# A graph layer's score lookups as three accumulating products, and a shorter score chain on VectorE

## The chip, the cores and the metric

The kernel runs on one core of one Trainium2 chip. The metric is the time of one execution on the device, in microseconds (us): the median of three runs of the kernel before is 4015.99 us (4011.62 to 4020.29). One further execution was recorded by the profiler.

## What is computed

N = 12,500 nodes with 256 features; 200,000 edges sorted by their destination, which is drawn as 12500·u², so that low numbers have many edges and high numbers few. Cut to what matters:

```
feat = layernorm(x)
ft   = (feat @ W).reshape(n, 4, 64)             # 4 heads
e    = e_src[src] + e_dst[dst]                  # sums of ft * w_att_src, ft * w_att_dst
e    = where(e >= 0, e, 0.2 * e)
ex   = exp(e - segment_max(e, dst)[dst])
m    = ft[src] * (ex / segment_sum(ex, dst)[dst] * dist)
x    = x + segment_sum(m, dst)
x    = x + experts(layernorm(x))                # router, 2 of 6 experts a node, 3 layers of 256
```

The kernel replaces the maximum of a node by a bound on it, since any common shift of a node's scores leaves the softmax as it is.

## The kernel before

**Stages.** The features stage writes one table row a node to memory: 256 products and 4 source scores (260 floats). The main stage (about 278 to 3172 us) does the edges, the last stage (3185 to 4008 us) the experts, in 103 tiles of 256 chosen (node, expert) slots.

**Main stage.** The edges are cut into 196 groups of 1024, each of 8 tiles of 128 edges; the nodes into 98 blocks of 128. An item is one pair of a group and a block that has edges in it: 294 items in 98 loop passes of three, in the order of the edges. The plan, a line of 16-bit numbers that the kernel computed itself, tells every engine the group, the block and the half flag of an item: 196 items use all 8 tiles, 98 only the first or last 4.

- POOL (`gather`, L975): 8 indirect DMAs a group fetch the table rows of the 1024 sources into a ring of 4 groups (`rows`). Before group g it waits for `slot_free`, which SP gives at L963 when DVE has done the last product (`weighted`) that reads the group four before.
- SP (`spread`, `announce`): broadcasts the group's destination numbers (`drow`, L938), and tells the others when a group has landed (`group_ready`, L944 to L946).
- ACT: `onehot` makes the transposed one-hot `by_node` (node by edge, bf16) in two passes, L1204 and L1207, three items ahead; `exp_item` takes the exponentials.
- PE: `look_up` (L1331), two items ahead, multiplies `by_node` with `look_parts`, which holds for each node 8 numbers (own score and bound for 4 heads) as three bf16 parts: 8 matmuls of 24 columns, one a tile, into `psE`. `sum_up` (L1345) multiplies the edge one-hot `by_edge` with the messages, fp32, 260 columns, 8 or 4 tiles, into `psA`.
- DVE (`item(k)`): for item k+1 the score, for item k the messages. `add_parts` (L1017) sums the three parts, `add_score` (L1024) adds the source scores, `wd` (L1044) multiplies exponentials and distances, `slope_score` is max(0.2z, z) (L1029) and the subtraction of the bound (L1031); then `msg` (L1051), the product that frees the ring's slot; then `fetch` reads the plan's words of item k+2, `add_sums` (L1067) takes PE's sums, and `edge_onehot` (L1008) makes `by_edge` of item k+1 in two instructions of 4 tiles each, full item or half.

After both blocks of a pair are summed, DVE, ACT and PE do the normalization and the router between items (49 times).

**Experts.** POOL gathers 2 x 128 input rows a tile (L1541) and scatters 2 x 128 result rows with addition (L1550); SP loads weights, PE does three layers.

Every matmul in the profile has a weight load of its own (10832 and 10833 in all); a fp32 matmul runs as two passes, each counted.

Of the kernel before, what the change touches and what calls it, by code (L numbers as in the profile page):

```python
# [5 lines left out]
F32 = mybir.dt.float32  # L6
# [20 lines left out]
ROW = D + HEADS  # L27
NX = 6
# [35 lines left out]
assert NG % RING == 0 and NQ * HB == NB and NQ % 2 == 0 and NCH * CI >= NI and EW == 2 * GE and NB % 2 == 0  # L64

# [249 lines left out]
def exact_bounds(nc, K, table, sched):  # L315
# [4 lines left out]
    with ExitStack() as ctx:  # L320
        sb = lambda n, s, d=F32: ctx.enter_context(nc.sbuf_tensor("xb_" + n, s, d))
        rows, drow, idx = sb("rows", [P, GT, ROW]), sb("drow", [P, GE]), sb("idx", [P, GT], I32)
# [46 lines left out]
        def _(pe):  # L369
            far = pe.value_load(K.far_apart[0:1, 0:1], min_val=0, max_val=1)  # L370
            with pe.If(far > 0):
                with pe.Fori(0, NI) as k:
                    pe.wait_ge(gathered, 16 * GT * (k + 1))
                    for j in range(GT):
                        if j:
                            pe.wait_ge(maxed, k * GT + j)
                        for h in range(HEADS):
                            m = nc.tensor.transpose(ps[:, h * P:(h + 1) * P],
                                                    rows[:, j, D + h:D + h + 1].broadcast_to([P, P]), K.ident[:, :])
                        m.then_inc(spread, 1)  # L380
# [42 lines left out]
def edge_tables(nc, edges, K, sched):  # L423
# [3 lines left out]
    with ExitStack() as ctx:  # L427
# [17 lines left out]
        tab_i = sb("tab_i", [1, PLAN], U16)  # L445
# [220 lines left out]
def constants(nc, K, W, att_src, att_dst):  # L666


    with ExitStack() as ctx:
# [30 lines left out]
        def _(dve):  # L700
# [10 lines left out]
            for c in range(2):  # L711
                st.did(nc.vector.tensor_reduce(K.wcat[:, c, D:D + 2 * HEADS],
                                               prod[:, c, :, :].rearrange("p i (h o) -> p (i h) o", h=HEADS),
                                               AX.X, ALU.add))


def features(nc, x, K, table):
# [3 lines left out]
    with ExitStack() as ctx:  # L721
# [3 lines left out]
        rowbuf = [sb(f"rowbuf{h}", [P, HB, ROW]) for h in range(2)]  # L725
# [78 lines left out]
        def _(act):  # L804
            def make_rows(q, h, it, more=True):
# [6 lines left out]
                for u in range(HB):  # L812
# [9 lines left out]
                    nc.scalar.activation(rowbuf[h][:, u, :], psF[k][:, 0:ROW], ACT.Copy).then_inc(row_made, 1)  # L822
                    nc.scalar.activation(K.scores[:, bass.ds(i, 1), :].rearrange("p a b -> p (a b)"),
                                         psF[k][:, D:D + 8], ACT.Copy).then_inc(scored, 1)
# [12 lines left out]
        def _(pe):  # L837
            def multiply(q, h, first=0):
# [11 lines left out]
                for u in range(HB):  # L850
# [8 lines left out]
                    for c in range(2):  # L859
                        m = nc.tensor.matmul(psF[k][:, 0:D + 8], xT[k][:, c * P:(c + 1) * P], K.wcat[:, c, :],  # L860
# [10 lines left out]
def main_stage(nc, K, table, x, sched, ydram, w, out):  # L871
# [3 lines left out]
    with ExitStack() as ctx:  # L875
# [7 lines left out]
        rows = sb("rows", [P, RING, GT, ROW])  # L883
# [6 lines left out]
        e_sum = [sb(f"e_sum{i}", [P, GT, 8]) for i in range(3)]  # L890
# [12 lines left out]
        plan = sb("plan", [1, PLAN], U16)  # L903
        less_base = sb("less_base", [P, NBD])
        look_parts = sb("look_parts", [P, NBD, 24], BF16)
        look_rest = sb("look_rest", [P, NBD, 8])
# [5 lines left out]
        wd = [a[:, 320:320 + GT * HEADS].rearrange("p (j h) -> p j h", h=HEADS) for a in psA]  # L912

# [6 lines left out]
        parts_added, z_added, z_sloped = sem("parts_added"), sem("z_added"), sem("z_sloped")  # L920
# [12 lines left out]
        def _(sp):  # L933
# [22 lines left out]
            regs = [sp.alloc_register(f"sp_rel{i}") for i in range(RING)]  # L956
            with sp.Fori(1, NCH) as c:
                sp.load(regs, plan[0:1, bass.ds(c * RING + REL, RING)])
                rel = [sp.snap(r, min_val=1, max_val=NI + 1) for r in regs]
# [29 lines left out]
        def _(dve):  # L989
            v = nc.vector  # L990
            HALF = GT // 2
            flat = lambda t: t.rearrange("p a n -> p (a n)")
            words = [[dve.alloc_register(f"dve_word{q}{i}") for i in range(4)] for q in range(3)]
            done, ready_pairs, due_pairs = [dve.alloc_register("dve_" + n) for n in ("done", "ready", "due")]

            def fetch(q, k):
                dve.load(words[q], plan[0:1, bass.ds(k * 4 + SUMS_AT, 4)])

            def rows_of(q):
                group = dve.snap(words[q][1], min_val=0, max_val=NG - 1)  # L1000
                return group, rows[:, bass.ds(group % RING, 1), :, :].rearrange("p a j n -> p (a j) n")

            def edge_onehot(q, h):

                block = dve.snap(words[q][2], min_val=0, max_val=NB)
                group = dve.snap(words[q][1], min_val=0, max_val=NG - 1)
                s = slice(h * HALF, (h + 1) * HALF)
# [6 lines left out]
            def add_parts(k, q):  # L1014

                dve.wait_ge(looked_up, k + 1)
                v.tensor_reduce(e_sum[q][:, :, :], psE[q][:, 0:GT * 24].rearrange("p (j n c) -> p j c n", n=3, c=8),  # L1017
                                AX.X, ALU.add).then_inc(parts_added, 1)
# [7 lines left out]
            def slope_score(k, q):  # L1026
                zz = z[q][:, :, :]
                dve.wait_ge(z_added, k + 1)
                v.scalar_tensor_tensor(zz, zz, SLOPE, zz, ALU.mult, ALU.max).then_inc(z_sloped, 1)  # L1029
                dve.wait_ge(z_sloped, k + 1)  # L1030
                v.tensor_tensor(zz, zz, e_sum[q][:, :, HEADS:8], ALU.subtract).then_inc(scored, 1)  # L1031

            def item(k, i):
# [6 lines left out]
                add_parts(k + 1, after)  # L1040
# [5 lines left out]
                slope_score(k + 1, after)  # L1046
                half = dve.snap(words[i][3], min_val=0, max_val=2)
                for case, tiles in ((0, slice(0, GT)), (1, slice(HALF, GT)), (2, slice(0, HALF))):
# [871 lines left out]
```

## Time and profile before

| what | value |
|---|---|
| runs, median (lowest to highest) | 4015.99 us (4011.62 to 4020.29) |
| the profiled execution's own time | 4009.63 us |
| its span, first to last instruction | 4007.9 us |
| mean granted clock of TensorE, share of full speed | 0.782 |
| busy: PE, PEld, DVE | 2348.8, 1845.6, 2040.8 us |
| busy: ACT, POOL | 1508.9, 2148.6 us |
| DMA | 393.52 MB, mean 98 GB/s |

PE is TensorE's matmul and PEld its weight load, which overlap; DVE is VectorE, ACT ScalarE, POOL GpSimd, SP SyncE. A "q" behind an engine's name is its sequencer, which runs the register, branch and semaphore instructions; those are not counted as busy. L12 is line 12 of the kernel. A row's idle time names what ended it ("issue": nothing that the profile shows; "remote": a semaphore whose sender the profile does not name).

### The profile page before, as it was taken

Reading aid. Unit: us, or ns where it says so; the run is one execution under the profiler, and the core shown is the slowest. Engines: PE = TensorE matmul, PEld = TensorE weight load, DVE = VectorE, ACT = ScalarE, POOL = GpSimd, SP = SyncE. Lnnn points to the kernel's source line nnn. Section 1 sums busy time; section 2 is a strip of 40 time slices with the busy share of each in tenths; the row PEclk is TensorE's granted clock in tenths of the full one; section 3 lists DMA queues with packets and bytes.
Section 4 is the critical chain, followed back from the end, with each engine's and each line's share of the span. In section 5 each row is a group of like instructions: output and inputs, shape, how many; then the busy total and the mean of one; then the engine's idle time right before and its main releaser. Section 6 shows DMA issues by size and latency. Waiting matters only on the chain. (4 is left out here: it accounts for less than half of the span.)

```text
span 4007.9 us, 53346 instructions
## 1 busy us (share of the span) xinstructions
PE 2348.8 (59%) x10832; PEld 1845.6 (46%) x10833; DVE 2040.8 (51%) x4705; ACT 1508.9 (38%) x2731; POOL 2148.6 (54%) x2064
## 2 busy tenths in 40 slices
PE   2743444454454455554455655565656489999996
PEld 1632333333333334343344444444435368777774
DVE  4543444354554455555565666666667783223332
ACT  0741222222332333333343434444445345444442
POOL 0026655556555545554555555555545167777775
PEclk9976666676776767677777777777777789999998
DMA  3443333333333333343333333333434324444453
GB/s 107 150 124 104 105 100 100 106 102 103 107 103 101 106 98 98 102 116 96 94 111 102 107 102 107 106 106 104 112 91 116 95 16 75 80 79 81 80 82 52
DMA packets 231865, 393.52 MB, mean 98 GB/s; under 512 B 55846, under 2 KB 148810, under 8 KB 230897
## 3 DMA queue, kind: packets, MB, share of 16 engines
q0 software_dynamic: 114816, 262.31, 27.5%
q1 hardware_dynamic: 77036, 91.35, 8.1%
q10 hardware_dynamic: 39924, 38.86, 2.9%
q8 instruction: 32, 0.52, 0.1%
q14 instruction: 57, 0.47, 0.0%
HBM read 324.55 MB, written 69.21 MB: 98 GB/s over the span
## 5 line engine op out<-in xcount | busy, mean ns | idle before, releaser
L975 POOL DMA_INDIRECT m_rows<-table,src_col x1568 | 1558.2, 994 | 1521.9 <-SPq L963 841.4
L1345 PE MATMUL m_A<-m_msg,m_by_edge 128*128 128x260 f32 x3920 | 1316.9, 499 | 1029.2 <-issue 766.1
L1345 PEld LDWEIGHTS m_A<-m_msg,m_by_edge 128*128 128x128 f32 x3920 | 966.7, 254 | 1305.4 <-issue 1109.1
L1051 DVE TENSOR_TENSOR m_msg<-m_rows,m_A 128x2048 f32<-128x2048 f32 (+1 forms) x294 | 568.1, 1932 | 105.2 <-issue 91.5
L1017 DVE TENSOR_REDUCE m_e_sum<-m_E 128x64 f32<-128x192 f32 x295 | 104.6, 355 | 776.8 <-remote 613.1
L1212 ACT ACTIVATE m_z<-m_z 128x32 f32<-128x32 f32 x295 | 67.7, 230 | 1126.1 <-DVE m_z L1031 803.6
L1204 ACT ACTIVATE m_apart<-m_drow,nid 128x1024 bf16 x297 | 341.3, 1149 | 314.3 <-issue 190.1
L1008 DVE SCALAR_TENSOR_TENSOR m_by_edge<-dst_col,m_less_base,row 128x512 f32<-128x512 f32 x590 | 420.1, 750 | 45.7 <-issue 40.1
L1550 POOL DMA_INDIRECT out<-x_con,x_to_i x206 | 329.3, 1598 | 108.4 <-issue 76.6
L1207 ACT ACTIVATE m_by_node<-m_apart,m_one 128x1024 bf16<-128x1024 bf16 x297 | 341.4, 1150 | 11.7 <-issue 2.0
L1717 DVE TENSOR_TENSOR x_con<-x_X,x_b 128x512 f32<-128x512 f32 x103 | 71.3, 692 | 390.0 <-DMA out<-x_con,x_to_i 360.6
L1541 POOL DMA_INDIRECT x_yr<-ydram,x_from_i x206 | 205.6, 998 | 66.0 <-issue 62.2
L1331 PE MATMUL m_E<-m_look_parts,m_by_node 128*128 x2368 | 118.5, 176 | 207.5 <-issue 178.3
L1331 PEld LDWEIGHTS m_E<-m_look_parts,m_by_node 128*128 128x128 bf16 x2368 | 110.6, 100 | 266.5 <-issue 230.4
L1831 PE MATMUL x_H<-x_yT,x_c 128*128 128x256 f32 x824 | 201.5, 388 | 11.7 <-issue 8.3
L1842 PE MATMUL x_X<-x_c,x_h 128*128 128x256 f32 x824 | 198.1, 384 | 4.1 <-DVEq L1724 2.9
L1776 ACT ACTIVATE x_h<-x_H,x_b 128x256 f32<-128x256 f32 x206 | 86.6, 471 | 299.6 <-PE x_H L1831 287.8
L1831 PE MATMUL x_G<-x_h,x_c 128*128 128x256 f32 x824 | 195.9, 381 | 2.8 <-issue 2.8
L1766 ACT ACTIVATE x_c<-x_w 128x512 f32 x309 | 182.8, 628 | 6.1 <-DVEq L1698 5.1
L1842 PEld LDWEIGHTS x_X<-x_c,x_h 128*128 128x128 f32 x824 | 158.5, 193 | 27.1 <-issue 5.1
L1067 DVE TENSOR_TENSOR m_sums<-m_sums,m_A 128x260 f32 x296 | 124.7, 421 | 90.5 <-issue 77.0
L1831 PEld LDWEIGHTS x_H<-x_yT,x_c 128*128 128x128 f32 x824 | 149.1, 191 | 43.4 <-issue 26.6
(246 smaller groups left out, 2385.8 us busy)
## 6 DMA issues: line engine op xcount, KB each, us to landing
m_drow<-dst_row SPq DMA_DIRECT2D x196, 256.0 KB
m_rows<-table,src_col POOLq DMA_INDIRECT x1568
ydram<-m_y ACTq DMA_DIRECT2D x49, 264.0 KB
table<-f_rowbuf SPq DMA_DIRECT2D x14, 910.0 KB, 5.3
m_xb<-in_x ACTq DMA_DIRECT2D x48, 256.0 KB
out<-m_x ACTq DMA_DIRECT2D x48, 256.0 KB
f_xin<-in_x SPq DMA_DIRECT2D x13, 896.0 KB, 6.9
x_w<-in_L_ffn_expert_w SPq DMA_DIRECT2D x18, 256.0 KB, 5.5
```

What stands on the lines that cost most here:

```text
L975: nc.gpsimd.indirect_dma_start(rows[:, g % RING, j, :], None, table, bass.IndirectOffsetOnAxis(ap=K.src_col[:, g, j:j + 1], axis=0)).then_ ...
L1008: v.scalar_tensor_tensor(by_edge[q][:, s, :], K.dst_col[:, bass.ds(group, 1), s].rearrange("p a j -> p (a j)").unsqueeze(2).broadcast_to([ ...
L1051: v.tensor_tensor(msg[i][:, tiles, 0:D].rearrange("p j (h n) -> p j h n", h=HEADS), rws[:, tiles, 0:D].rearrange("p j (h n) -> p j h n", h ...
L1204: a.activation(apart[i][:, :], drow[:, bass.ds(g % RING, 1), :].rearrange("p a n -> p (a n)"), ACT.Abs, bias=K.nid[:, bass.ds(b, 1)], scal ...
L1207: a.activation(by_node[i][:, :], apart[i][:, :], ACT.Relu, bias=one[:, 0:1], scale=-1.0)\
L1331: m = t.matmul(psE[i][:, 24 * j:24 * j + 24], by_node[i][:, j * P:(j + 1) * P], look_parts[:, bass.ds(b, 1), :].rearrange("p a n -> p (a n)"),
L1345: m = t.matmul(psA[i][:, 0:ROW], by_edge[i][:, j, :], msg[i][:, j, :], start=(j == tiles[0]), stop=(j == tiles[-1]))
L1541: g.indirect_dma_start(yr[t % YR][:, i, :], None, ydram, bass.IndirectOffsetOnAxis(ap=from_i[:, 2 * t + i:2 * t + i + 1], axis=0))\
L1550: g.indirect_dma_start(out, bass.IndirectOffsetOnAxis(ap=to_i[:, 2 * t + i:2 * t + i + 1], axis=0), con[t % CR][:, i, :], None, bounds_che ...
L1766: a.activation(into[t % 2][:, :, :].rearrange("p c n -> p (c n)"), of[:, bass.ds(expert(t), 1), :, :].rearrange("p e c n -> p (e c n)"), A ...
L1831: i = t_.matmul(ps[t % 2][:, m * TILE:(m + 1) * TILE], weight[t % 2][:, c, m * P:(m + 1) * P], of[t % 2][:, c, :], start=(c == 0), stop=(c ...
L1842: m = t_.matmul(psX[t % 2][:, i * D:(i + 1) * D], h2[t % 2][:, c, i * P:(i + 1) * P], c3[t % 2][:, c, :], start=(c == 0), stop=(c == 1))
```

## The change

1. `look_up` issues for each tile three matmuls of 8 columns that accumulate in `psE`, one for each bf16 part, in place of one of 24 columns. `add_parts` and `e_sum` go.
2. The looked-up table holds for each node (0.2·own − bound, own − bound) for the 4 heads, and the node rows in memory are 264 floats wide (`LINE`): 4 columns of 0.2·score stand ahead of the 4 scores. `add_score` is one addition of 64 numbers a partition straight from `psE`; `larger_score` takes the maximum of the two columns. The chain of DVE from lookup to score has 2 instructions in place of 4.
3. `number_in_block` (L1024 after) writes destination minus block base, 8 numbers a partition, to a piece of `psA`; `edge_onehot` is one comparison, in three branches: 8 tiles, or only the 4 that the item uses. PE waits for one count an item.
4. The plan has 32-bit words. Each engine bounds the words that it uses as an index from below by a register maximum after the load.
5. In the experts, POOL's loop gathers `YR` tiles first and then scatters ahead of each gather. The gathers' own wait for `con_made` goes, and the scatter's bound comes from a register set once. The order of the DMAs of POOL is unchanged: eight tiles' gathers, then a scatter and a gather in turn.

```diff
-        rows = sb("rows", [P, RING, GT, ROW])
+        rows = sb("rows", [P, RING, GT, LINE])
...
-            def edge_onehot(q, h):
+            def number_in_block(q):
 
                 block = dve.snap(words[q][2], min_val=0, max_val=NB)
...
-                v.scalar_tensor_tensor(
-                    by_edge[q][:, s, :],
-                    K.dst_col[:, bass.ds(group, 1), s].rearrange("p a j -> p (a j)").unsqueeze(2).broadcast_to([P, HALF, P]),
-                    less_base[:, bass.ds(block, 1)], K.row[:, :].unsqueeze(1).broadcast_to([P, HALF, P]),
-                    ALU.add, ALU.is_equal).then_inc(edge_onehots, 1)
...
+                v.tensor_scalar(in_block[q], K.dst_col[:, bass.ds(group, 1), :].rearrange("p a j -> p (a j)"),
+                                less_base[:, bass.ds(block, 1)], None, ALU.add).then_inc(relative, 1)
+
+            def edge_onehot(k, q):
+
+                half = dve.snap(words[q][3], min_val=0, max_val=2)
+                for case, tiles in CASES:
+                    with dve.If(half == case):
+                        n = tiles.stop - tiles.start
+                        dve.wait_ge(relative, k + 1)
+                        v.tensor_tensor(by_edge[q][:, tiles, :], in_block[q][:, tiles].unsqueeze(2).broadcast_to([P, n, P]),
+                                        K.row[:, :].unsqueeze(1).broadcast_to([P, n, P]), ALU.is_equal)\
+                         .then_inc(edge_onehots, 1)
...
             def add_score(k, q):
                 group, rws = rows_of(q)
                 dve.wait_ge(group_ready, group + 1)
-                dve.wait_ge(parts_added, k + 1)
-                v.tensor_tensor(z[q][:, :, :], e_sum[q][:, :, 0:HEADS], rws[:, :, D:ROW], ALU.add).then_inc(z_added, 1)
...
+                dve.wait_ge(looked_up, k + 1)
+                v.tensor_tensor(e_both[q][:, :, :], e_of(q), rws[:, :, D:LINE], ALU.add).then_inc(both_added, 1)
+
+            def larger_score(k, q):
+                dve.wait_ge(both_added, k + 1)
+                v.tensor_tensor(z[q][:, :, :], e_both[q][:, :, 0:HEADS], e_both[q][:, :, HEADS:8], ALU.max)\
+                 .then_inc(scored, 1)
...
                 fetch((i + 2) % 3, k + 2)
+                number_in_block(after)
                 add_sums(k, before, after)
-                edge_onehot(after, 0)
-                edge_onehot(after, 1)
+                edge_onehot(k + 1, after)
...
                 for j in range(GT):
-                    m = t.matmul(psE[i][:, 24 * j:24 * j + 24], by_node[i][:, j * P:(j + 1) * P],
-                                 look_parts[:, bass.ds(b, 1), :].rearrange("p a n -> p (a n)"),
-                                 start=True, stop=True)
+                    for n in range(3):
+                        m = t.matmul(psE[i][:, 8 * j:8 * j + 8], by_node[i][:, j * P:(j + 1) * P],
+                                     look_parts[:, bass.ds(b, 1), 8 * n:8 * n + 8].rearrange("p a n -> p (a n)"),
+                                     start=(n == 0), stop=(n == 2))
...
-            for t in range(YR - 1):
+            for t in range(YR):
                 gather(t)
             for t in range(NT):
-                if t + YR - 1 < NT:
-                    if t:
-                        pool.wait_ge(con_made, t)
-                    gather(t + YR - 1)
                 scatter(t)
+                if t + YR < NT:
+                    gather(t + YR)
```

DVE, the score chain of one item in the main loop, from the lookup's result to the message product. A row is one instruction with what it waits for; an ISA row is the sequencer's own. Before:

```order
L1017 TENSOR_REDUCE m_e_sum<-m_E 128x64 [waits m_looked_up]
L1000 ISA
L1024 ISA [waits m_parts_added,m_group_ready]
L1024 TENSOR_TENSOR m_z<-m_e_sum,m_rows 128x32
L1044 ISA [waits m_exped]
L1044 TENSOR_TENSOR m_A<-m_msg,dist_col 128x32
L1029 SCALAR_TENSOR_TENSOR m_z<-m_z 128x32 [waits m_z_added]
L1031 TENSOR_TENSOR m_z<-m_z,m_e_sum 128x32 [waits m_z_sloped]
L1049 COMPARE_AND_BRANCH
L1051 ISA [waits m_wd_made]
L1051 TENSOR_TENSOR m_msg<-m_rows,m_A 128x8x256
```

After:

```order
L1044 ISA [waits m_looked_up]
L1044 TENSOR_TENSOR m_e_both<-m_E,m_rows 128x64
L1061 ISA [waits m_exped]
L1061 TENSOR_TENSOR m_A<-m_msg,dist_col 128x32
L1048 TENSOR_TENSOR m_z<-m_e_both 128x32 [waits m_both_added]
L1066 COMPARE_AND_BRANCH
L1068 ISA [waits m_wd_made]
L1068 TENSOR_TENSOR m_msg<-m_rows,m_A 128x8x256
```

The reduction and the subtraction are gone, the scaling became a maximum: two instructions stand ahead of `msg` besides the product of L1044 (L1061 after), and the wait on PE's lookup has moved to the addition.

DVE again, from the message product to the end of the item, where the one-hot is made. Before:

```order
L1056 ISA
L997 TENSOR_LOAD m_plan
L1067 ISA [waits m_added,m_summed]
L1067 TENSOR_TENSOR m_sums<-m_sums,m_A 128x260
L1005 ISA
L1008 SCALAR_TENSOR_TENSOR m_by_edge<-dst_col,m_less_base,row 128x512
L1005 ISA
L1008 REGISTER_ALU
L1008 SCALAR_TENSOR_TENSOR m_by_edge<-dst_col,m_less_base,row 128x512
```

After:

```order
L1073 ISA
L1013 TENSOR_LOAD m_plan
L70 ISA
L1024 REGISTER_ALU
L1024 TENSOR_SCALAR m_A<-dst_col,m_less_base 128x8
L1084 ISA [waits m_added,m_summed]
L1084 TENSOR_TENSOR m_sums<-m_sums,m_A 128x260
L1031 COMPARE_AND_BRANCH
L1034 TENSOR_TENSOR m_by_edge<-m_A,row 128x1024 [waits m_relative]
L1031 UNCONDITIONAL_BRANCH
L1031 COMPARE_AND_BRANCH
L1034 TENSOR_TENSOR m_by_edge<-m_A,row 128x512 [waits m_relative]
```

The two comparisons of 512 became one small addition ahead of the sums and one comparison of 1024 or 512 behind a branch.

PE, the lookup of one item, with the load of its plan words behind it. Before:

```order
L1331 ISA [waits m_node_onehots]
L1331 MATMUL m_E<-m_look_parts,m_by_node 128x24 x8
L1325 ISA
L1325 TENSOR_LOAD m_plan
L1404 ISA
```

After:

```order
L1356 ISA [waits m_node_onehots]
L1356 MATMUL m_E<-m_look_parts,m_by_node 128x8
L1356 ISA
L1356 MATMUL m_E<-m_look_parts,m_by_node 128x8
L1356 ISA
L1356 MATMUL m_E<-m_look_parts,m_by_node 128x8 x22
L1349 ISA
```

Eight matmuls, each with its weight load, became 24.

## Rows read from the trace of the kernel before

**Rows 1.** The page, part 1: span, and busy us xinstructions of each engine.

```profile
span 4007.9 us, 53346 instructions
...
PE 2348.8 (59%) x10832; PEld 1845.6 (46%) x10833; DVE 2040.8 (51%) x4705; ACT 1508.9 (38%) x2731; POOL 2148.6 (54%) x2064
```

**Rows 2.** Busy us by stage (main, experts), granted clock, DMA share, GB/s.

```profile
278.00:3172.00 2894.00, 1500.31 (x6860) 1156.25 (x6860) 1589.56 (x3475) 1013.04 (x1519) 1553.86 (x1564) 0.72 0.37 103
3185.00:4008.00 823.00, 698.32 (x3287) 574.83 (x3287) 311.28 (x738) 379.83 (x853) 588.25 (x482) 0.95 0.45 73
```

**Rows 3.** POOL's waits: us in total, times, longest us.

```profile
POOL m_rows L975 <- SPq L963: 841.4, 114, 16.1
POOL m_rows L975 <- issue: 680.5, 1454, 229.2
```

**Rows 4.** DVE's longest waits, same columns.

```profile
DVE m_e_sum L1017 <- remote: 613.1, 80, 21.9
```

**Rows 5.** Timeline, 613 to 631 us: start, us, engine line op [idle before <-releaser].

```profile
613.06 0.95 POOL L975 DMA_INDIRECT m_rows<-table,src_col  x1 [1.91 <-issue]
...
618.90 0.19 PEld L1345 LDWEIGHTS m_A<-m_msg,m_by_edge 128*128 128x128 f32 x1 [1.67 <-issue]
...
620.32 0.38 PE L1345 MATMUL m_A<-m_msg,m_by_edge 128*128 128x260 f32 x1 [2.26 <-issue]
...
623.20 0.59 PE L1345 MATMUL m_A<-m_msg,m_by_edge 128*128 128x260 f32 x1 [2.49 <-issue]
...
625.58 0.36 DVE L1017 TENSOR_REDUCE m_e_sum<-m_E 128x64 f32<-128x192 f32 x1 [11.13 <-remote]
...
626.22 0.19 DVE L1024 TENSOR_TENSOR m_z<-m_e_sum,m_rows 128x32 f32<-128x32 f32 x1 [0.28 <-DVE m_e_sum L1017]
...
626.57 0.18 DVE L1029 SCALAR_TENSOR_TENSOR m_z<-m_z 128x32 f32<-128x32 f32 x1
626.58 0.41 PE L1331 MATMUL m_E<-m_look_parts,m_by_node 128*128 x8
...
626.78 0.19 DVE L1031 TENSOR_TENSOR m_z<-m_z,m_e_sum 128x32 f32<-128x32 f32 x1
...
627.12 2.29 DVE L1051 TENSOR_TENSOR m_msg<-m_rows,m_A 128x2048 f32<-128x2048 f32 x1
...
629.71 0.95 POOL L975 DMA_INDIRECT m_rows<-table,src_col  x1 [6.87 <-SPq L963]
...
631.02 0.34 DVE L1017 TENSOR_REDUCE m_e_sum<-m_E 128x64 f32<-128x192 f32 x1
```

**Rows 6.** Groups of DVE by form: busy us, mean ns of one, idle before.

```profile
L1008 DVE SCALAR_TENSOR_TENSOR m_by_edge<-dst_col,m_less_base,row 128x512 f32<-128x512 f32 x590 | 420.1, 750 | 45.7 <-issue 40.1 <-remote 3.0 <-DVE m_sums L1067 2.5
...
L1051 DVE TENSOR_TENSOR m_msg<-m_rows,m_A 128x1024 f32<-128x1024 f32 x98 | 119.7, 1222 | 66.9 <-issue 66.9
...
L1717 DVE TENSOR_TENSOR x_con<-x_X,x_b 128x512 f32<-128x512 f32 x103 | 71.3, 692 | 390.0 <-DMA out<-x_con,x_to_i 360.6 <-PE x_X L1842 26.5 <-issue 2.9
...
L1076 DVE TENSOR_SCALAR m_den<-m_sums 128x8 f32 x49 | 9.0, 184 | 48.2 <-issue 47.8 <-DVE m_sums L1067 0.2
```

**Rows 7.** Groups of PE's lookups, same columns.

```profile
L1331 PE MATMUL m_E<-m_look_parts,m_by_node 128*128 x2368 | 118.5, 176 | 207.5 <-issue 178.3 <-ACT m_by_node L1207 28.7
...
L1331 PEld LDWEIGHTS m_E<-m_look_parts,m_by_node 128*128 128x128 bf16 x2368 | 110.6, 100 | 266.5 <-issue 230.4
```

**Rows 8.** Groups of POOL's gathers, main and experts.

```profile
L975 POOL DMA_INDIRECT m_rows<-table,src_col x1568 | 1558.2, 994 | 1521.9 <-SPq L963 841.4 <-issue 680.5
...
L1541 POOL DMA_INDIRECT x_yr<-ydram,x_from_i x206 | 205.6, 998 | 66.0 <-issue 62.2 <-DVEq L1698 3.5 <-DVEq L1724 0.3
```

**Rows 9.** Timeline of POOL in the experts: one tile's two scatters.

```profile
3502.71 1.62 POOL L1550 DMA_INDIRECT out<-x_con,x_to_i  x1 [0.45 <-issue]
3504.64 1.58 POOL L1550 DMA_INDIRECT out<-x_con,x_to_i  x1 [0.30 <-issue]
```

**Rows 10.** The page, part 6: the features' stores, KB each, us to landing.

```profile
table<-f_rowbuf SPq DMA_DIRECT2D x14, 910.0 KB, 5.3
```

More of the change, by code:

```diff
@@ L64, with not_negative @@
 assert NG % RING == 0 and NQ * HB == NB and NQ % 2 == 0 and NCH * CI >= NI and EW == 2 * GE and NB % 2 == 0
+def not_negative(engine, into, word):
+    engine.reg_alu(into, word, 0, ALU.max)
 def identity(nc, ident, done, count):
@@ L724, in features @@
         xn = [sb(f"xn{h}", [P, HB, D]) for h in range(2)]
-        rowbuf = [sb(f"rowbuf{h}", [P, HB, ROW]) for h in range(2)]
+        rowbuf = [sb(f"rowbuf{h}", [P, HB, LINE]) for h in range(2)]
         xT = [sb(f"xT{i}", [P, 2 * P]) for i in range(2)]
@@ L889, in main_stage @@
         z = [sb(f"z{i}", [P, GT, HEADS]) for i in range(3)]
-        e_sum = [sb(f"e_sum{i}", [P, GT, 8]) for i in range(3)]
+        e_both = [sb(f"e_both{i}", [P, GT, 8]) for i in range(3)]
         msg = [sb(f"msg{i}", [P, GT, ROW]) for i in range(3)]
@@ L991, in _ @@
             HALF = GT // 2
+            CASES = ((0, slice(0, GT)), (1, slice(HALF, GT)), (2, slice(0, HALF)))
             flat = lambda t: t.rearrange("p a n -> p (a n)")
             words = [[dve.alloc_register(f"dve_word{q}{i}") for i in range(4)] for q in range(3)]
-            done, ready_pairs, due_pairs = [dve.alloc_register("dve_" + n) for n in ("done", "ready", "due")]
+            groups = [dve.alloc_register(f"dve_group{q}") for q in range(3)]
+            done, ready_pairs, due_pairs, due_word = [dve.alloc_register("dve_" + n) for n in ("done", "ready", "due", "due_word")]
@@ L1045, in item @@
                                 .unsqueeze(2).broadcast_to([P, GT, HEADS]), ALU.mult).then_inc(wd_made, 1)
-                slope_score(k + 1, after)
+                larger_score(k + 1, after)
                 half = dve.snap(words[i][3], min_val=0, max_val=2)
-                for case, tiles in ((0, slice(0, GT)), (1, slice(HALF, GT)), (2, slice(0, HALF))):
+                for case, tiles in CASES:
                     with dve.If(half == case):
@@ L1180, in _ @@
             words = [[act.alloc_register(f"act_word{q}{i}") for i in range(2)] for q in range(3)]
-            done, routed, ready_pairs, due_pairs = [act.alloc_register("act_" + n) for n in ("done", "routed", "ready", "due")]
+            groups = [act.alloc_register(f"act_group{q}") for q in range(3)]
+            done, routed, ready_pairs, due_pairs, due_word = [act.alloc_register("act_" + n) for n in ("done", "routed", "ready", "due", "due_word")]
             def fetch(q, k):
                 act.load(words[q], plan[0:1, bass.ds(k * 2 + NODE_AT, 2)])
+                not_negative(act, groups[q], words[q][0])
             def load_x(pair):
@@ L1194, in onehot @@
             def onehot(k, i, early=False):
[L1197 removed]
+                g = act.snap(groups[i], min_val=0, max_val=NG - 1)
                 b = act.snap(words[i][1], min_val=0, max_val=NB)
@@ L1321, in _ @@
             words = [[pe.alloc_register(f"pe_word{q}{i}") for i in range(2)] for q in range(3)]
-            done, routed, ready_pairs, due_pairs = [pe.alloc_register("pe_" + n) for n in ("done", "routed", "ready", "due")]
+            done, routed, ready_pairs, due_pairs, due_word = [pe.alloc_register("pe_" + n) for n in ("done", "routed", "ready", "due", "due_word")]
             def fetch(q, k):
```

82 lines of the change are left out of this document (44 added, 38 removed).

## The prediction

> **What bounds the kernel now.** I read the busy times first [rows 1]: no engine passes 59% of the span, so no total decides. By stage, the main stage has 2,894 of the 4,008 us, and there POOL is busy 1,554 us and DVE 1,590 [rows 2]: each about half. So each waits for the other. POOL's waits say how often: 114 times, 841.4 us in all, until SP passes on that DVE's message product freed a slot of the ring [rows 3]. A mean wait is 841.4 / 114 = 7.4 us.
>
> Why DVE is late is seen in the timeline [rows 5]. POOL starts a group at 613.06. DVE then does nothing for 11.13 us, until 625.58. PE, which had matmuls ready, issues one at 620.32 and the next at 623.20, with idle time that nothing in the profile explains, and its weight loads come as thinly. Soon after POOL's last gather has ended (its next starts at 629.71 after 6.87 us of idleness, so it ended at 622.84) both run at full speed: reduction 625.58, addition 626.22, `msg` 627.12 to 629.41, and 0.30 us later POOL starts. I call such stretches **stalls**: while gathers run, engines at some point hardly issue any more. On DVE alone the wait before the reduction has this form 80 times, 613.1 us [rows 4]. So a gap of POOL holds the end of a stall, one score chain, one `msg`, and now and then a whole further item.
>
> The experts are another regime: POOL is busy 588 of 823 us and PE 698 [rows 2].
>
> **The change, part by part.** The sum is made against the profiled execution: 4,009.6 us, its span and 1.7 us around it. The median of the runs shown is 6.4 us (0.16%) above it.
>
> *Score chain.* Now 625.58 to 627.12 = 1.54 us from the reduction to `msg` [rows 5]. The reduction goes with all up to the addition: 626.22 − 625.58 = 0.64. One of two dependent instructions on z goes: 626.78 − 626.57 = 0.21. The addition takes 64 numbers instead of 32; it lies between today's addition (0.19) and the reduction of 192 (0.36), and I add 0.07. That is −0.78 us each time the chain lies in a gap of POOL: 114 × 0.78 = **−89 us**. Elsewhere it is hidden under the gathers. Bounds: nothing, if the lookup is late instead, and −89.
>
> *One-hot.* An item has two comparisons, 2 × 0.750 = 1.50 us [rows 6]. After: one of 1,024 (nearest row 1.222) plus the small addition (0.184) = 1.41, or for a half item one of 512 (nearest row 0.692) plus 0.184 = 0.88. It comes after `msg`, so it delays POOL only where a gap holds more than one item. An item at full speed takes 631.02 − 625.58 = 5.44 us [rows 5], so the gaps have room for 841 / 5.44 = 155 items, 41 more than there are gaps; a third of them are half items: 41 × (0.09 × 2/3 + 0.62 / 3) = **−11 us** (0 if no gap holds a second item, 41 × 0.62 = −25 if all of these were half items).
>
> *Lookups on PE.* Eight pairs of weight load and matmul took 0.41 us at full speed [rows 5], 0.051 each (all 2,368 matmuls together keep PE busy 118.5 us, 0.050 each [rows 7]), so 16 more cost 0.82 us an item. In the gap they run beside DVE's chain, two items ahead, and `sum_up` waits for `msg` anyway: cost at nothing. If that cover goes (the lookup is what DVE waits for), it is 114 × 0.82 = +93 us.
>
> *Instructions.* This is the term that speaks against the change. PE issues 16 more matmuls and 16 more weight loads an item, DVE two instructions fewer: +30. How many has an item? The main stage holds 20,278 of the 31,165 instructions on engines [rows 1, 2], 65%; of all 53,346, with the sequencers' own, that share is 34,700, or 118 for each of 294 items. So an item grows by a quarter, to 148. No row says what starts a stall. If it comes after a number of instructions, whichever they are, a stretch of gathers finishes 20% less of the items: of the 294 − 155 = 139 done under gathers, 28 move into the gaps, at 5.44 − 0.78 = 4.7 us each: +131 us. If it comes by time or by gathers alone: 0. In the timeline PE's small pairs run at 0.05 us while a DVE instruction takes 0.2 to 2.3, so I do not take them for full ones, nor for nothing: half, **+66 us**. Both ends stay for the range.
>
> Here a rule bears on the choice. The row shows PE, its weight loads and DVE held at the same time, from inside a run of gathers until shortly after it [rows 5]. The Trainium skill, "NOTIFIC — the notification-queue block", section "Overflow: three behaviours, one of which stalls the engine", says that the block which writes a record for what the engines execute holds its producers back when its own input fills. By that rule every instruction counts alike, and the sum has +131 in place of +66. The trace agrees so far as all engines are held at once; it does not name the cause.
>
> *Wider rows.* The gather of 264 floats took 998 ns, that of 260 took 994 [rows 8]: 4 ns × 1,568 = +6 us where POOL is not waiting, which is over two thirds of the stage: **+4**. The 14 stores of the features grow by 1.5% of 5.3 us [rows 10]: **+1**, with the 4 further columns of the features' products.
>
> *Experts.* POOL's DMA order is unchanged; the removed wait had always been met, since the scatter one tile earlier waits for the same count. What goes is two register instructions a tile: the first scatter of a tile starts 0.45 us after the gather, the second 0.30 after the first [rows 9]. At most 0.15 × 103 = 15 us, at least nothing (DVE and PE may set the pace): **−8**.
>
> *Plan words.* Same number of loads; one register maximum an item on DVE and on ACT, which lies in the idle time of the sequencers: nothing; it is in the counts above.
>
> Sum: −89 − 11 + 66 + 4 + 1 − 8 = −37: 3,972.6, and 6.4 more in terms of the runs' median: **3,979 us**.
>
> **The rivals.**
>
> *Instructions cost their full price* (PE's queue at the lookups, under gathers): −37 + 65 = +28, 4,044 us. It decides once more than 66 + 37 = 103 of the 131 us are paid. For it: the stalls hit PE's queue as well as DVE's [rows 5], and the rule above. Against: nothing shows that a 0.05 us pair weighs as much as any other. With lookups that also lie on the path it reaches up to 4,044 + 93 / 2 = 4,090.
>
> *Instructions cost nothing* (stalls follow the gathers): −37 − 66 = −103, 3,913 us. For it: the stall ends with the gathers.
>
> *DVE is the limit throughout.* Then each item saves 0.78 + 0.09 (full) or 0.78 + 0.62 (half): 196 × 0.87 + 98 × 1.40 = 308 us, 3,700 us. For it: DVE's busy time is the largest of the stage [rows 2]. Against: it is idle 45% of it, and 613 us of stalls do not shrink with its work [rows 4].
>
> *The change leaves the gaps as they are*: the gap's end is set by PE or ACT instead (lookup or `by_node` late), the score chain's gain is lost, and with it most of the rest: about 4,016 us.
>
> **How the numbers follow.** My forecast 0.38, full price 0.32, no price 0.20, DVE throughout 0.04, unchanged 0.06. A measurement of this kernel can tell about 0.2% (8 us) from no change. Forecast: 0.30 faster, 0.05 same, 0.03 slower; full price: 0.02, 0.05, 0.25; no price and DVE: 0.24 faster; unchanged: 0.01, 0.04, 0.01. In all 0.57 faster, 0.14 same, 0.29 slower. The range goes from below the no-price case, 3,890, to 4,080, just short of the full price with late lookups; it leaves out DVE throughout and the two tails. The forecast's own range is 3,930 to 4,025.
>
> **What would show it.** Right: DVE from addition to `msg` near 0.75 us; POOL's waits on SP near 841 − 37 us; PE's busy time up by 100 to 240 us without DVE waiting for the lookup. Full price: the 80 waits of 613 us grow, and POOL's waits rise over 860 us. No price: stalls as before and POOL's waits near 740 us. Wrong would be a DVE that waits for PE's lookups at full speed, or an experts stage that changes by over 15 us.

## The result

The changed kernel is slower: 4093.15 us (median of 8 runs, 4083.23 to 4103.89) against 4014.09 us (8 runs, 4006.29 to 4021.33) of the kernel before, a ratio of 1.0197 with a 95% interval of 1.0177 to 1.0217, or +79 us. The forecast was 3,979 us, so the sign was wrong. In a comparison on another chip, where both were also profiled, the ratio was 1.0193 (1.0157 to 1.0230). The kernel before differs by up to 2% between chips (3,935 to 4,014 us), so ratios below are to its runs on the same chip.

### The profile page after: what moved, and what is told of

It is laid out like the page before. It is cut to its first block and busy times, and to the rows that moved or that the text cites. A ratio compares the mean times of both kernels' runs of the same rounds, so it can differ in the third digit from the quotient of the medians.

```text
span 4086.4 us, 62964 instructions
## 1 busy us (share of the span) xinstructions
PE 2575.6 (63%) x15568; PEld 2001.6 (49%) x15569; DVE 1826.6 (45%) x4118; ACT 1510.9 (37%) x2731; POOL 2096.1 (51%) x2064
## 3 DMA queue, kind: packets, MB, share of 16 engines
q0 software_dynamic: 114816, 265.53, 27.1%
## 5 line engine op out<-in xcount | busy, mean ns | idle before, releaser
L989 POOL DMA_INDIRECT m_rows<-table,src_col x1568 | 1505.5, 960 | 1654.5 <-SPq L977 981.6
L1370 PE MATMUL m_A<-m_msg,m_by_edge 128*128 128x260 f32 x3920 | 1377.6, 503 | 805.5 <-issue 608.5
L1044 DVE TENSOR_TENSOR m_e_both<-m_E,m_rows 128x64 f32<-128x64 f32 x295 | 65.9, 223 | 1370.2 <-remote 1284.6
L1356 PEld LDWEIGHTS m_E<-m_look_parts,m_by_node 128*128 128x128 bf16 x7104 | 248.1, 99 | 375.0 <-issue 340.3
L1356 PE MATMUL m_E<-m_look_parts,m_by_node 128*128 x7104 | 263.2, 167 | 261.3 <-issue 254.4
L1034 DVE TENSOR_TENSOR m_by_edge<-m_A,row 128x1024 f32<-128x1024 f32 (+1 forms) x295 | 307.3, 1042 | 29.3 <-issue 29.2
L1857 PEld LDWEIGHTS x_G<-x_h,x_c 128*128 128x128 f32 x824 | 157.5, 191 | 27.7 <-issue 6.1
```

Of the source, the lines that this page charges most:

```text
L989: nc.gpsimd.indirect_dma_start(rows[:, g % RING, j, :], None, table, bass.IndirectOffsetOnAxis(ap=K.src_col[:, g, j:j + 1], axis=0)).then_ ...
L1034: v.tensor_tensor(by_edge[q][:, tiles, :], in_block[q][:, tiles].unsqueeze(2).broadcast_to([P, n, P]), K.row[:, :].unsqueeze(1).broadcast_ ...
L1356: m = t.matmul(psE[i][:, 8 * j:8 * j + 8], by_node[i][:, j * P:(j + 1) * P], look_parts[:, bass.ds(b, 1), 8 * n:8 * n + 8].rearrange("p a ...
L1370: m = t.matmul(psA[i][:, 0:ROW], by_edge[i][:, j, :], msg[i][:, j, :], start=(j == tiles[0]), stop=(j == tiles[-1]))
L1857: i = t_.matmul(ps[t % 2][:, m * TILE:(m + 1) * TILE], weight[t % 2][:, c, m * P:(m + 1) * P], of[t % 2][:, c, :], start=(c == 0), stop=(c ...
```

## The profile after, beside the rows of before

The page's part 1 for the changed kernel: the span, and busy time with instructions of each engine.

```profile
span 4086.4 us, 62964 instructions
...
PE 2575.6 (63%) x15568; PEld 2001.6 (49%) x15569; DVE 1826.6 (45%) x4118; ACT 1510.9 (37%) x2731; POOL 2096.1 (51%) x2064
```

PE's matmuls rose from 10,832 to 15,568, its busy time by 227 us; DVE's busy time fell by 214 us [rows 1]. The work moved as written. What did not follow is the time: less work on DVE, and a longer span.

The waits of POOL in the changed kernel (us in total, times, longest), and the group of its gathers (busy us, mean ns of one, idle before).

```profile
POOL m_rows L989 <- SPq L977: 981.6, 135, 14.3
POOL m_rows L989 <- issue: 672.9, 1433, 231.0
```

```profile
L989 POOL DMA_INDIRECT m_rows<-table,src_col x1568 | 1505.5, 960 | 1654.5 <-SPq L977 981.6 <-issue 672.9
```

These rows hold nearly the whole result. POOL waits 135 times in place of 114, 981.6 us in place of 841.4 [rows 3]: +140. Its gathers take 960 ns in place of 994, 1,505.5 us in place of 1,558.2 [rows 8]: −53. Its other idle time fell by 8. That makes +80; the two spans differ by 78.5, with some 6 us less in the experts (below). One wait is hardly shorter, 981.6 / 135 = 7.27 us against 7.38: there are 21 more of them.

The timeline of the changed kernel around one such wait (start, us, engine, line, idle before).

```profile
637.47 0.59 PE L1370 MATMUL m_A<-m_msg,m_by_edge 128*128 128x260 f32 x1 [2.26 <-issue]
638.88 0.10 PEld L1356 LDWEIGHTS m_E<-m_look_parts,m_by_node 128*128 128x128 bf16 x1 [2.54 <-issue]
640.27 0.17 PE L1356 MATMUL m_E<-m_look_parts,m_by_node 128*128 x1 [2.21 <-issue]
...
640.97 0.77 PE L1356 MATMUL m_E<-m_look_parts,m_by_node 128*128 x23 [0.54 <-issue]
641.29 0.23 DVE L1044 TENSOR_TENSOR m_e_both<-m_E,m_rows 128x64 f32<-128x64 f32 x1 [16.55 <-remote]
641.52 0.20 DVE L1061 TENSOR_TENSOR m_A<-m_msg,dist_col 128x32 f32<-128x32 f32 x1
641.63 0.19 DVE L1048 TENSOR_TENSOR m_z<-m_e_both 128x32 f32<-128x32 f32 x1
...
641.90 2.29 DVE L1068 TENSOR_TENSOR m_msg<-m_rows,m_A 128x2048 f32<-128x2048 f32 x1
...
644.50 0.95 POOL L989 DMA_INDIRECT m_rows<-table,src_col  x1 [6.46 <-SPq L977]
```

From the addition to `msg` DVE now needs 641.90 − 641.29 = 0.61 us where it needed 1.54 [rows 5], and the 23 remaining products of a lookup take 0.77 us once they run. Both steps are as short as forecast or shorter. But ahead of them the same pattern as before stands: DVE idle for 16.55 us, PE issuing one weight load or product about every 1.4 us (637.47, 638.88, 640.27), now also in the middle of a lookup. POOL's gap was 6.46 us. In the whole run DVE's unexplained wait before its first score instruction more than doubled, from 613.1 us [rows 4] to 1,284.6 (the last line of the next fence), though the span grew by 78.5 only.

The groups of DVE that replace those of [rows 6], and POOL's scatters in the experts.

```profile
L1034 DVE TENSOR_TENSOR m_by_edge<-m_A,row 128x1024 f32<-128x1024 f32 x197 | 240.1, 1219 | 8.2 <-issue 8.2
...
L1034 DVE TENSOR_TENSOR m_by_edge<-m_A,row 128x512 f32<-128x512 f32 x98 | 67.2, 685 | 21.1 <-issue 21.1
L1024 DVE TENSOR_SCALAR m_A<-dst_col,m_less_base 128x8 f32 x295 | 66.0, 224 | 4.4 <-issue 4.4
L1044 DVE TENSOR_TENSOR m_e_both<-m_E,m_rows 128x64 f32<-128x64 f32 x295 | 65.9, 223 | 1370.2 <-remote 1284.6 <-issue 72.0 <-PE m_E L1356 11.2
```

```profile
L1576 POOL DMA_INDIRECT out<-x_con,x_to_i x206 | 329.2, 1598 | 102.4 <-issue 70.1 <-DMA out<-x_con,x_to_i 22.1 <-DVEq L1750 10.2
```

The one-hot takes 1,219 or 685 ns, the small addition 224 (forecast 1,222, 692 and 184). From the first gather of the experts to the end of the span it took 707 us, before 713: the −8 of the experts came as −6.

## The experiments

**The parts, alone.** First the lookup alone in 24 products, with VectorE as before, so that nothing but PE's instructions changes.

```diff
-                    m = t.matmul(psE[i][:, 24 * j:24 * j + 24], by_node[i][:, j * P:(j + 1) * P], ...)
+                    for n in range(3):
+                        m = t.matmul(psE[i][:, 24 * j + 8 * n:24 * j + 8 * n + 8], by_node[i][:, j * P:(j + 1) * P], ...)
```

> The kernel before, with the lookup alone in 24 products of 8 columns (each to its own place in PSUM; VectorE's reduction and all else as before). Theory A (a stall under the gathers sets in after a number of instructions of all engines, so PE's 32 more an item cost): +130 to +190 us, stalls before VectorE's first score instruction grow from 613 us to over 1,000. Rival B (PE's short pairs cost nothing, the slowdown comes from another part of the change): -10 to +25 us, stalls near 613 us.

Measured: 4083.64 against 3940.13 us, 1.0364 (1.0347 to 1.0381): +143 us. POOL's waits and VectorE's in this run:

```profile
POOL m_rows L975 <- SPq L963: 916.5, 131, 14.6
```

```profile
DVE m_e_sum L1017 <- remote: 1009.3, 133, 24.6
```

And PE's idle time before lookup products, here and in the kernel before:

```profile
PE m_E L1332 <- issue: 461.3, 415, 5.3
```

```profile
PE m_E L1331 <- issue: 178.3, 90, 14.7
```

So the added pairs cost, as theory A has it, though one takes PE only 0.03 to 0.05 us at full speed: 415 times PE was idle ahead of one for no reason that the profile shows, in place of 90. VectorE's unexplained wait before its first score instruction went from some 600 to 1,009 us.

Then the other way round: the changed kernel with the lookup of before, a reduction ahead of the addition, and all else as changed.

```diff
-                    for n in range(3):
-                        m = t.matmul(psE[i][:, 8 * j:8 * j + 8], ...
+                    m = t.matmul(psE[i][:, 24 * j:24 * j + 24], ...
...
-                v.tensor_tensor(e_both[q][:, :, :], e_of(q), rws[:, :, D:LINE], ALU.add)...
+                v.tensor_tensor(e_both[q][:, :, :], e_sum[q][:, :, :], rws[:, :, D:LINE], ALU.add)...
```

> The changed kernel, with the lookup put back to 8 products of 24 columns and a reduction ahead of the addition; the two score columns, the maximum, the half one-hot, the wide words, the wide rows and the experts' order stay. Theory A: 60 to 110 us under the kernel before (about 3,930). Rival B: as slow as the changed kernel, +50 to +90 us.

Measured: 4002.35 against 3940.13, 1.0152 (1.0135 to 1.0169): +62 us. Neither theory: without a single added product the rest of the change is a loss on this chip. Repeated on another chip:

> The changed kernel with 8 lookup products of 24 columns and the reduction once more, on another chip if it comes to one: the kernel before took 3,940 us on the chip of the first try and 4,000 to 4,014 us on two others. If that chip only scales all times, again +1.5% (60 us); if the parts' times there were ordinary and only the kernel before was fast, -0.5% to +0.3%.

Measured: 3990.64 against 3935.49, 1.0148 (1.0128 to 1.0168). The loss came again. The row of VectorE's wait in this run:

```profile
DVE m_e_sum L1042 <- remote: 540.9, 74, 18.5
```

Without the added products it is about as long as in the kernel before (613 and 580 us in its two traces).

The half one-hot alone, on the kernel before:

```diff
-                edge_onehot(after, 0)
-                edge_onehot(after, 1)
+                edge_onehot(k + 1, after)
```

with `number_in_block` ahead of `add_sums`, as in the change.

> The kernel before, with the one-hot alone as one small addition and one comparison of 8 or 4 tiles. Theory A: -5 to -30 us (the saving lies mostly under the gathers or behind the message product). Rival B (the comparison out of PSUM disturbs PE): +20 us or more.

Measured: 4033.29 against 3940.13, 1.0225 (1.0207 to 1.0243): +93 us, and once more on the second chip:

> The kernel before with the half one-hot alone once more. If the chip of the first try only scales all times, again +2.2% (90 us); otherwise +0.2% to +0.8%.

Measured: 4032.97 against 3935.49, 1.0249 (1.0230 to 1.0269). POOL's waits and its gathers in that run:

```profile
POOL m_rows L977 <- SPq L965: 916.6, 116, 15.4
```

```profile
L977 POOL DMA_INDIRECT m_rows<-table,src_col x1568 | 1503.7, 959 | 1598.7 <-SPq L965 916.6 <-issue 682.1
```

A part that takes work off VectorE made the kernel slower. POOL's gathers got shorter, 959 ns, and its waits longer, 916.6 us.

How far this carries is open. The chips of these tries are the two on which the kernel before was fastest, 3,940 and 3,935 us; in the four other comparisons it took 3,997 to 4,014. These chips are not faster throughout: from the first gather of the experts to the end the half one-hot alone took 719 and 713 us, the kernel before 713 and 712 on others. So the difference should lie in the main stage; but no trace of the kernel before was taken on these two chips, and neither part was run alone on a chip where it takes 4,000 us. Beside that figure their times, 3,991 to 4,002 and 4,033 us, would be no loss and a small one. What each of the two chips does show is that the change without its products is faster than the half one-hot alone, by 31 and 42 us: the two score columns with their maximum, the wider words and rows and the experts' order gain something together.

**The whole, on one chip.** Both kernels unchanged, and the changed one with the old one-hot.

> The kernel before, unchanged, to have its trace on this chip. Every theory: within 0.3% of the kernel before; stalls of VectorE near 613 us if its time is near 4,014 us, fewer if it is near 3,940 us.

Measured: 4001.09 against 4000.16, 1.0004 (0.9989 to 1.0019).

> The changed kernel, unchanged, beside its parts on this chip. Theory A (PE's added instructions outweigh the shorter chain): +60 to +160 us on the kernel before, and slower than the version with 8 products by at least 60 us. Rival E (the half one-hot is what costs): about as slow as that version.

Measured: 4071.28 against 4000.16, 1.0193 (1.0157 to 1.0230). As ratios this is only 0.4% (18 us) above the change without its products, where theory A had at least 60 us; the two were run on different chips.

> The changed kernel with the old one-hot (two comparisons of 4 tiles, each with its addition). Theory A: the half one-hot saves 5 to 30 us, so this is slower than the changed kernel by that. Rival E (the half one-hot costs by itself, as the run with it alone was 93 us slower): 60 to 100 us faster than the changed kernel.

Measured: 4054.52 against 4000.16, 1.0155 (1.0135 to 1.0175). That is 17 us under the changed kernel, where theory A had it slower and rival E 60 to 100 us faster; the two intervals overlap, so what the half one-hot costs or saves there can't be told. The parts don't add up (143 + 93 alone on one chip, 71 together on another), so none of these figures can be taken as the price of a part in the whole.

**What the stalls hang on.** As many semaphore increments on PE's queue as the change adds instructions there:

```diff
+                    for _ in range(32):
+                        pe.sem_inc(spare, 1)
```

> The kernel before, with 32 semaphore increments that nobody waits for on PE's queue behind each lookup: as many instructions as the change adds there, but none for the array. Theory A (every instruction counts): +100 to +190 us, like the lookups in 24 products. Rival C (only weight loads and products count): under +30 us.

Measured: 4481.64 against 3940.13, 1.1355 (1.1312 to 1.1397): +541 us. The row of the increments (duration min, median, max in ns) and VectorE's waits:

```profile
L1404 PEldq EVENT_SEMAPHORE  x9408: 2/51/1395, 289.8 to 3623.1; - x196
```

```profile
DVE m_e_sum L1018 <- remote: 824.7, 104, 16.0
DVE m_e_sum L1018 <- PE m_E L1332: 492.3, 122, 13.3
```

Rival C's figure was far off, but the run does not decide against it. An increment takes 51 ns in the median, so 32 take 1.6 us an item and 294 items 480 us of PE's queue, and VectorE now waits 492 us for PE's lookups outright. The 541 us can be this time alone; that an instruction without work for the array weighs as much as a product is not shown by it.

Half the bytes in each gather, the same number of DMA instructions (the kernel leaves out half of each row):

```diff
-                        rows[:, g % RING, j, :], None, table,
+                        rows[:, g % RING, j, 0:ROW // 2], None, table.rearrange("r (h c) -> (r h) c", h=2),
```

> The kernel before, with gathers of 130 floats in place of 260: as many DMA instructions and packets, half the bytes; the other half of the ring is filled with zeros once, so messages and scores are not the reference's. Theory F (the stalls come from the bytes that are in flight): stalls of VectorE fall from 613 us to under 150 and the time by 300 us or more. Rival G (they come from the number of packets or of POOL's instructions): stalls stay above 400 us, the time changes by under 100 us.

Measured: 4000.12 against 4000.16, 1.0004 (0.9986 to 1.0022). The group of its gathers:

```profile
L975 POOL DMA_INDIRECT m_rows<-table,src_col x1568 | 1550.8, 989 | 1516.2 <-SPq L963 837.7 <-issue 678.5
```

Theory F fell: the bytes change nothing, neither the gather (989 ns) nor POOL's waits (837.7 us) nor VectorE's (604 us). Nor do the packets, which the expectation took as unchanged: those of the gathers' queue fell from 114,816 to 89,728.

Then POOL itself was slowed: a fill after every gather, and a longer one after every group.

```diff
+                if g:
+                    pool.wait_ge(idled, g)
+                nc.gpsimd.memset(idle[:, 0:2560], 0.0).then_inc(idled, 1)
```

> The kernel before, with a fill of 128 columns on POOL after every gather (about 0.2 us; nobody reads it), so that gathers follow each other less densely. Theory H (the stall comes from what the gathers put through per us together with the engines' instructions): stalls of VectorE fall below 350 us, and the time by 30 to 150 us although POOL works 320 to 470 us more. Rival I (a stall comes after so many instructions or gathers, however dense): stalls above 500 us, time 0 to +300 us.

Measured: 3838.06 against 3935.49, 0.9760 (0.9740 to 0.9780): −97 us, though VectorE's unexplained wait stayed at 639 us, against what theory H says of it. The fill mostly took the place of idle time between two gathers (0.30 us before, 0.16 beside it now): they start every 1.34 us in place of 1.26.

> The kernel before, with one fill of 2,560 columns on POOL after every group of 8 gathers (about 2.2 us), so that no run of gathers is longer than one group. Theory H and theory A both: a pause lets the engines recover, stalls of VectorE fall below 350 us, the time falls by 50 to 300 us although POOL works 430 us more. Rival I2 (a pause so short doesn't end a stall): stalls above 500 us, time +100 to +300 us.

Measured: 3678.77 against 3935.49, 0.9347 (0.9323 to 0.9372): −257 us. POOL's gathers and its fills, and VectorE's waits:

```profile
L977 POOL DMA_INDIRECT m_rows<-table,src_col x1568 | 1573.7, 1004 | 739.3 <-issue 675.3 <-SPq L965 64.0
L982 POOL MEMSET m_idle<- 128x2560 f32 x196 | 441.2, 2251 | 0.0
```

```profile
DVE m_e_sum L1022 <- PE m_E L1336: 251.7, 62, 7.2
DVE m_e_sum L1022 <- issue: 230.9, 81, 10.3
DVE m_e_sum L1022 <- remote: 83.2, 32, 4.6
```

POOL works 441 us more and waits for slots 64 us in place of some 840; VectorE's unexplained wait falls to 83 us, while those that end with PE's lookup or with nothing named grow, from 64.5 and 98.9 us in the first trace of the kernel before. All three together fall from 776.5 to 565.8 us. A kernel whose POOL is made to do 441 us of nothing gets 6.5% faster: what it lost before was not POOL's time but everyone else's under its dense gathers.

**Pauses on the changed kernel.** The same fill, a shorter one (0.97 us), and a longer one (3.10 us).

> The changed kernel with the pause of 2,560 columns on POOL after every group. Theory A (the change loses by its added instructions because they bring the stalls on earlier): without long runs of gathers the change no longer loses; 0.915 to 0.935 of the kernel before, at or under the kernel before with the same pause (0.935). Rival J (PE's 24 products an item are too slow by themselves): 0.95 or more, with VectorE waiting for PE's lookups at full speed.

Measured: 3779.03 against 3997.15, 0.9447 (0.9422 to 0.9472), between the two theories. The stalls did not go as in the kernel before:

```profile
DVE m_e_both L1049 <- remote: 797.0, 129, 15.2
```

> The changed kernel with a shorter pause, 1,024 columns (about 0.9 us). Theory A with a recovery that needs as long as the backlog is large: stalls come back in part (200 to 500 us), 0.93 to 0.98 of the kernel before. If any pause between groups is enough: 0.86 to 0.91.

Measured: 4058.09 against 3997.15, 1.0150 (1.0130 to 1.0170), outside both ranges: a pause of 0.97 us leaves VectorE's unexplained wait at 1,220 us.

> The kernel before with the shorter pause of 1,024 columns. Theory A: fewer stalls than the changed kernel with the same pause, so faster than it by 20 to 100 us if stalls remain; if none remain, within 30 us of it.

Measured: 3944.33 against 3997.15, 0.9870 (0.9844 to 0.9896).

> The changed kernel with 8 lookup products of 24 columns and the reduction, and the shorter pause. Theory A: fewest instructions of PE and less work on VectorE together, so the fastest of the three with the short pause, by 10 to 60 us. Rival E (the half one-hot costs by itself): slower than the kernel before with the short pause.

Measured: 4019.47 against 3997.15, 1.0044 (1.0029 to 1.0059), not the fastest of the three: 1.8% above the kernel before with this pause. These three ran on one chip, one where the kernel before takes 3,997 us, and split the loss there: with the short pause the changed kernel is 114 us (2.8%) behind the kernel before, 39 of them by the 24 products in place of 8 with their reduction, and 75 by the rest of the change. Without a pause it loses 1.9%. With the longer one the ratios give 1.1%, but the times, 3,779 and 3,679 us, 2.7%: two chips, so this loss has no sure size.

> The changed kernel with a longer pause, 3,584 columns (about 3.15 us) after every group; POOL then works at least 196 x (9.85 + 3.15 + 0.3) = 2,607 us in the main stage. Theory A (the change needs more recovery because it issues more instructions, and loses by nothing else): the remaining 797 us of stalls fall under 300, and the time to 0.91 to 0.935 of the kernel before. Rival J (PE's 24 products are too slow by themselves): 0.945 or more, since only the pause grew.

Measured: 3853.50 against 4001.72, 0.9621 (0.9596 to 0.9645). Missed in time and in the stalls. For the time the rows say why: the pause itself became the bound. POOL waits for slots only 144 us, but its fills take 608 us.

```profile
L991 POOL DMA_INDIRECT m_rows<-table,src_col x1568 | 1505.9, 960 | 818.0 <-issue 673.7 <-SPq L979 144.3
L996 POOL MEMSET m_idle<- 128x3584 f32 x196 | 608.2, 3103 | 0.0
```

```profile
DVE m_e_both L1049 <- remote: 817.0, 122, 15.4
```

```profile
1610.20 0.96 POOL L991 DMA_INDIRECT m_rows<-table,src_col  x1 [0.16 <-issue]
...
1623.22 0.95 POOL L991 DMA_INDIRECT m_rows<-table,src_col  x1 [0.16 <-issue]
...
1636.26 0.96 POOL L991 DMA_INDIRECT m_rows<-table,src_col  x1 [0.16 <-issue]
```

A group takes 13.03 us (first gathers of three groups in the timeline), 196 of them 2,554 us. VectorE's wait was to fall under 300 us and stayed at 817. So this run doesn't tell whether the changed kernel would lose nothing without stalls.

> The changed kernel with 8 lookup products of 24 columns and the reduction, with the pause of 2,560 columns. Theory A: few stalls, as in the kernel before with this pause, and POOL's gathers 40 to 70 us shorter in all: 0.915 to 0.935 of the kernel before. Rival E (the half one-hot costs by itself): 0.95 or more.

Measured: 3720.60 against 4001.72, 0.9294 (0.9270 to 0.9318).

```profile
L992 POOL DMA_INDIRECT m_rows<-table,src_col x1568 | 1506.0, 960 | 847.7 <-issue 674.8 <-SPq L980 172.9
L997 POOL MEMSET m_idle<- 128x2560 f32 x196 | 440.9, 2250 | 0.1
```

```profile
DVE m_e_sum L1047 <- remote: 160.1, 39, 7.4
```

With this pause the products are what keeps the wait long: 160 us without them, 797 with them, and 0.9294 against 0.9447, on two chips where the kernel before takes 4,002 and 3,997 us. Whether the rest of the change still loses is open: by its ratio it is ahead of the kernel before with the same pause (0.9347), by its time 42 us behind, and the two were not run on one chip. Both beat the kernel before and the changed one by 5% or more.

## Why the prediction was wrong

- **What bounds the kernel** held: POOL's waits for slots decide, and stalls under its gathers make VectorE late. The difference between the two kernels is that of POOL's waits and gathers, +140 − 53 − 8 us.
- **Score chain (−89 us)**: the step behind it failed. The chain itself shrank more than forecast, 1.54 to 0.61 us, but I took the gaps of POOL to stay 114 in number and each to shrink with it, by 0.78 us. A gap shrank by 0.11 us, and there were 21 more. What the shorter chain is worth in time was not measured by itself. That it is worth nothing is not shown: the changed kernel with the old one-hot (1.0155) lies well under the lookups in 24 products alone (1.0364), though on another chip.
- **Instructions (+66 us)** were mis-sized. Half of the full price was taken; alone the added pairs cost 143 us, near the full +131 that was the upper bound, and the signs named for the full price came: DVE's stalls grew, and POOL's waits rose over 860 us. With the rest of the change in place they cost less: 39 us with the short pause on one chip, 18 by the ratios without one. The Trainium skill, "NOTIFIC — the notification-queue block", section "Overflow: three behaviours, one of which stalls the engine", has the block that records instructions hold its producers back when its own pipeline fills. By that rule the full +131 would have stood in the sum. No run shows which unit holds the engines back, and that it is this block is not shown.
- **One-hot (−11 us)** had the wrong sign when made alone: +93 and +97 us, on the two chips where the kernel before is fastest. Its durations came as forecast; what failed is that less work on VectorE would shorten POOL's gaps or leave them alone.
- **Lookups on PE (0)** as busy time were hidden as said: 24 products take about 0.8 us, and VectorE waited for them 11.2 us in all.
- **Wider rows (+4)** can't be seen: the gathers got shorter, a gain of 53 us that I had not foreseen. It is not the rows, since the run with the half one-hot alone has 959 ns with the old ones. Nor is it the comparison alone: with the old one-hot the changed kernel's gathers take 966 ns, not 991.
- **Experts (−8)** came as −6.
- The rival *instructions cost their full price* gave 4,044 us and had 0.32. It named a cost that the products have, but not the whole of the loss: without any added product the rest of the change, forecast as a gain, lost 55 to 62 us on two chips and 75 with the short pause on a third. So it was not right either, and 4,093 lies past it.

What stays open: why the half one-hot alone, and the change without its products, lose time although they add few instructions (53,642 and 53,490 in all, against 53,346). Both make the gathers shorter by some 50 us, so that less is done beside them. POOL's waits grow by 74 us with the half one-hot alone (842.9 to 916.6) and by 41 to 49 without the products (884.3 and 892.0), which only makes up for the gathers; these are traces of different chips. The traces do bear out that a faster VectorE runs into the stall sooner. A stall shows in the register and branch instructions of VectorE, ScalarE, TensorE and SyncE: most last under 0.3 us, but in the first trace of the kernel before 698 last 0.65 to 0.80 us, all but one of them under a run of gathers (gathers that follow each other within 2 us) or within 3 us of its end. The first such instruction comes in the median 8.7 us after a run of gathers began in both traces of the kernel before, 7.8 in both of the half one-hot, 7.1 and 7.7 without the products, 6.5 and 7.1 in the changed kernel, and in all of these after some 150 to 180 instructions of all engines. With the 24 products alone it is 8.2 us and 194 instructions. That the earlier stall is what loses the time is argued, not shown.

## What to carry to other kernels

When engines that have work ready sit idle under "issue", count the instructions that a change adds as well as their durations, and do not expect a shorter chain on the waiting engine to shorten the wait. Ask first what ends the idleness: here it was the end of a dense run of indirect gathers, and a pause of 2.25 us after every 8 of them was worth 6.5%, more than the 89 us that the forecast gave the score chain at most. Test parts alone and together, and on one chip: here the kernel before differed by up to 2% between chips, as much as the change, and the parts did not add.

## What the hardware showed that was not expected

Under dense indirect gathers the other engines slowed, PE to one product or weight load about every 1.4 us, and register and branch instructions to about 0.7 us each. The bytes of the gathers don't matter for it (1.0004 with half of them). A pause of 2.25 us after 8 gathers does (0.935, and VectorE's unexplained wait down to 83 us); one of 0.97 us hardly (0.987, 595 us). Gathers started every 1.34 us in place of 1.26 gave 0.976 with the wait unchanged, so that gain has another cause, which is open.

Some gathers take longer beside VectorE's comparison of two inputs from SBUF with a scalar: of the gathers in the trace of the unchanged kernel on the second comparison's chip, the 506 with nothing on VectorE beside them took 953 ns on average, the 400 with mostly L1008 beside them 1,092. With the comparison reading one input from PSUM, in another instruction, there was no such difference (956 and 955 ns in the last run with the half one-hot alone). In the changed kernel with the old one-hot it was small: 956 ns for the 755 with nothing beside them, 990 for the 294 with mostly that comparison.
